# Folding the LoRA product into quantized FFN weights, 512-token tiles, and three normalizations shared with GpSimd

### What is the reference?

```python
def fake_quant_weight(w, bits=BITS):          # bits = 8
    qmax = 2.0 ** (bits - 1) - 1
    scale = jnp.max(jnp.abs(w)) / qmax
    wq = jnp.clip(jnp.round(w / scale), -qmax - 1, qmax) * scale
    return w + jax.lax.stop_gradient(wq - w)

def qat_lora_linear(x, W, b, A, B):           # LoRA rank 16, SCALING = 2
    base = jnp.einsum('bsi,oi->bso', x, fake_quant_weight(W)) + b
    lora = jnp.einsum('bsr,or->bso', jnp.einsum('bsi,ri->bsr', x, A), B)
    return base + SCALING * lora

h = qat_lora_linear(hidden_states, W_fc, b_fc, A_fc, B_fc)       # 1024 -> 4096
h = jax.nn.gelu(h, approximate=False)
h = qat_lora_linear(h, W_proj, b_proj, A_proj, B_proj)           # 4096 -> 1024

x = x + attn0(layernorm(x)); x = x + ffn0(layernorm(x))
x = x + attn1(layernorm(x)); x = x + ffn1(layernorm(x))
```

### Which lines change?

The LoRA product is computed once per weight and added to the quantized weight. For W_fc, TensorE adds A·B to the integers (through an identity matmul) and ScalarE writes the sum back; for W_proj, TensorE makes A·B and VectorE adds it. The pieces of A come by small loads on GpSimd's queue through two slots. The K=16 matmuls and the two x·A steps are gone from the tiles. The tile is 512 tokens, so there are four. In three normalizations (the first two, and the one before the last block) a quarter of the normalizing products goes to GpSimd. Buffers are moved to suit: W_proj's stream and the residual share a two-slot ring.

```diff
-    FT = 256
+    FT = min(512, T)
...
-            for kk in range(KT):
+            for kk in (0, 1, 2, 4, 5, 6):
...
+        def xh2_g(g):
+            for kk in (3, 7):
+                for n in range(NT):
+                    sl = slice(n * NSZ, (n + 1) * NSZ)
+                    g.tensor_sub(SCR[3][:], Hr[kk][:, sl], EX[0][:, sl])
+                    g.chain()
+                    g.tensor_mul(XBF[kk][:, sl], SCR[3][:], EX[1][:, sl])
+                    g.chain()
...
+        aring = Ring(k, [ASL[0:16, 0:128], ASL[0:16, 128:256]],
+                     ["ar0", "ar1"], issue_eng="gpsimd")
...
+        def merge_chunk(kk, c, dst, bs_ap, a_hbm, qv_tok, first, evac,
+                        bs_tok, merged):
+            asl, atok = aring.load(ali[0],
+                                   a_hbm[0:16, kk * 128:(kk + 1) * 128])
+            for h in range(2):
+                b = abk[0] % 4
...
+                if evac == "s":
...
+                        t.matmul(PB[b][:], asl, bgr, start=True, stop=False)
+                        t.matmul(PB[b][:], IDN[:], dgr, start=False,
+                                 stop=True)
...
+                        s.activation(dgr, PB[b][:], AF.Copy)
...
+                else:
...
+                        t.matmul(PB[b][:], asl, bgr, start=True, stop=True)
...
+                        v.scalar_tensor_tensor(dgr, PB[b][:], 1.0,
+                                               dgr, OP.mult, OP.add)
...
+            aring.release(ali[0], ("tensor", k.snap("tensor")))
...
         pass2(WFCT, [(kk, c) for c in range(4) for kk in range(8)],
...
+        for (kk, c, qv_tok) in fcq:
+            merge_chunk(kk, c, fc_dst, BSF, AFC, qv_tok, fc_first, "s",
+                        bsf_tok, fcm_ready)
...
+        ring2 = Ring(k, [SC[:, 0:1024], SC[:, 1024:2048]], ["qp0", "qp1"],
+                     issue_eng="sync", free=[ring2_free, ring2_free])
...
         for tt in range(NFT):
...
-            def mxa(t, tsl=tsl):
...
                         for kk in range(KT):
                             t.matmul(PB[bs + gi][:, 0:FT], wfc_sl(kk, m),
                                      XBF[kk][:, tsl], start=(kk == 0),
-                                     stop=False)
-                        t.matmul(PB[bs + gi][:, 0:FT], bpf_sl(m), XA,
-                                 start=False, stop=True)
+                                     stop=(kk == KT - 1))
...
-            def mxa2(t):
...
+            if tt == 0:
+                pr_first = [True]
+                for (kk, c, qv_tok) in prq:
+                    merge_chunk(kk, c, pr_dst, BSP, APR, qv_tok,
+                                pr_first, "v", bsp_tok, prm)
+                prm_toks = list(prm.values())
             for g in range(2):
...
                         for kk in range(32):
                             t.matmul(PB[bs + gi][:, 0:FT],
                                      wpr_sl(kk)[:, mo * 128:(mo + 1) * 128],
-                                     hm_sl(kk), start=(kk == 0), stop=False)
-                        t.matmul(PB[bs + gi][:, 0:FT], bpp_sl(mo), XA2,
-                                 start=False, stop=True)
+                                     hm_sl(kk), start=(kk == 0),
+                                     stop=(kk == 31))
...
-                eng = "vector"
+                eng = "vector" if li4 % 4 != 3 else "gpsimd"
```

More of the change, by code:

```diff
@@ L198, in build @@
     WFCT = din("WFCT", [D, 4096]); WPRT = din("WPRT", [4096, D])
-    AFCT = din("AFCT", [D, 16]); BFCT = din("BFCT", [16, 4096])
-    APRT = din("APRT", [4096, 16]); BPRT = din("BPRT", [16, D])
+    AFC = din("AFC", [16, D]); BFCT = din("BFCT", [16, 4096])
+    APR = din("APR", [16, 4096]); BPRT = din("BPRT", [16, D])
     WKT = din("WKT", [D, D]); WVT = din("WVT", [D, D])
@@ L204, in build @@
     SM_IN = din("SM", [128, 120])
+    IDNI = din("IDNI", [128, 128])
     spk = "ExternalOutput" if debug else "Internal"
@@ L223, in build @@
     ONESB = nc.alloc_sbuf_tensor("ONESB", [128, 128], BF16)
-    AFCB = nc.alloc_sbuf_tensor("AFCB", [128, 128], BF16)
-    ONE1 = nc.alloc_sbuf_tensor("ONE1", [1, 128], F32)
+    IDN = nc.alloc_sbuf_tensor("IDN", [128, 128], BF16)
+    ASL = nc.alloc_sbuf_tensor("ASL", [16, 256], BF16)
     ABACK = nc.alloc_sbuf_tensor("ABACK", [128, 8], F32)
@@ L248, in build @@
                    "at0", "at1", "rr0", "rr1", "rr2", "rr3",
-                   "ob0", "ob1", "ob2", "ob3"):
+                   "ob0", "ob1", "ob2", "ob3",
+                   "qp0", "qp1", "ar0", "ar1"):
             k.chan(cn)
-        for wn in ("wz", "wh", "afcb", "aprb", "bfc", "bpr",
+        for wn in ("wz", "wh", "afcb", "aprb", "bfc", "bpr", "idn",
                    "wk", "wv", "wr", "wo", "fw1", "fa1", "fa2"):
@@ L438, in p0v @@
             v.memset(ONESB[:], 1.0)
-            v.memset(ONE1[:], 1.0)
             v.memset(ABACK[:], 0.0)
@@ L462, in build @@
         smalls_s = ("scalar", k.snap("scalar"))
+        gdma("idn", IDN[:], IDNI)
         gdma("wz", w8_out(Hf[4]), w8_in(WZ, 0))
@@ L467, in build @@
         gdma("wh", w8_out(Hf[7]), w8_in(WH, 1))
-        gdma("afcb", AFCB[:].rearrange("p (a c) -> p a c", a=8),
-             AFCT.rearrange("(a p) c -> p a c", p=128))
         def ln1_tok(kk, n):
@@ L479, in build @@
         xhat_tok = {}
-        k.dep(["vector"], at=tmax(ln1_rows))
+        k.dep(["vector", "gpsimd"], at=tmax(ln1_rows))
         def xh_v(v):
-            for kk in range(KT):
+            for kk in (0, 1, 2, 4, 5, 6):
                 for n in range(NT):
@@ L490, in build, with xh_g @@
         k.V(xh_v)
-        xhat_all = [("vector", k.snap("vector"))]
+        def xh_g(g):
+            for kk in (3, 7):
+                for n in range(NT):
+                    sl = slice(n * NSZ, (n + 1) * NSZ)
+                    g.tensor_sub(SCR[3][:], Xr[kk][:, sl], EX[0][:, sl])
+                    g.chain()
+                    g.tensor_mul(XBF[kk][:, sl], SCR[3][:], EX[1][:, sl])
+                    g.chain()
+                xhat_tok[kk] = ("gpsimd", k.ch["gpsimd"].val)
+        k.G(xh_g)
+        xhat_all = [("vector", k.snap("vector")), ("gpsimd", k.snap("gpsimd"))]
         for pair, ch in ((0, "spx01"), (2, "spx23"), (4, "spx45")):
@@ L633, in build @@
         mloop_T = ("tensor", k.snap("tensor"))
-        MXT = EXf[3][0:32, 1024:1056]
-        MXT2 = EXf[3][0:32, 1056:1088]
         def pass1_fin(fcol, qcol, bank, vtok):
-            k.dep(["gpsimd"], at=tmax(vtok, ("tensor", k.snap("tensor"))))
+            k.dep(["gpsimd"], at=tmax(vtok))
             def tree(g, fcol=fcol):
@@ L644, in pass1_fin, with onev @@
             k.G(tree)
-            k.dep(["tensor"], ["gpsimd"])
+            ONE1R = SC[0:1, 2048:2176]
+            def onev(v):
+                v.memset(ONE1R, 1.0)
+                v.mark()
+            k.V(onev)
+            k.dep(["tensor"], ["gpsimd", "vector"])
             def bcm(t, bank=bank):
                 bank_wait(t, [bank])
-                t.matmul(PB[bank][:, 0:1], ONE1[:], MX[0:1, 13:14],
+                t.matmul(PB[bank][:, 0:1], ONE1R, MX[0:1, 13:14],
                          start=True, stop=True)
@@ L702, in cmb @@
                         e.tensor_add(Hr[m][:, sl], tmp[:], slot)
-                        comb_done[(m, n)] = ("vector", e.mark())
+                        comb_done[(m, n)] = (eng, e.mark())
                     k.V(cmb)
@@ L749, in build @@
         xh2_tok = {}
-        k.dep(["vector"], at=tmax(ln2_rows))
+        k.dep(["vector", "gpsimd"], at=tmax(ln2_rows))
         def xh2_v(v):
-            for kk in range(KT):
+            for kk in (0, 1, 2, 4, 5, 6):
                 for n in range(NT):
@@ L760, in build @@
         k.V(xh2_v)
-        xh2_all = [("vector", k.snap("vector"))]
+        def xh2_g(g):
+            for kk in (3, 7):
+                for n in range(NT):
+                    sl = slice(n * NSZ, (n + 1) * NSZ)
+                    g.tensor_sub(SCR[3][:], Hr[kk][:, sl], EX[0][:, sl])
+                    g.chain()
+                    g.tensor_mul(XBF[kk][:, sl], SCR[3][:], EX[1][:, sl])
+                    g.chain()
+                xh2_tok[kk] = ("gpsimd", k.ch["gpsimd"].val)
+        k.G(xh2_g)
+        xh2_all = [("vector", k.snap("vector")), ("gpsimd", k.snap("gpsimd"))]
         gdma("bfc", bc16(EXf[2])[0:16, 0:4096], BFCT,
@@ L766, in build @@
              max_dma_last_dim=8192)
[L767 to L776, removed]
+        BSF = bc16(EXf[2])[0:16, 0:4096]
+        gdma("bpr", bc16(SC)[0:16, 4096:5120], BPRT,
+             gate=[("vector", k.snap("vector")),
+                   ("tensor", k.snap("tensor"))])
@@ new lines, in build, with bsf_s, bsp_s @@
+        BSP = bc16(SC)[0:16, 4096:5120]
+        k.dep(["scalar"], at=tmax(("gd_bfc", 16), qfc_tok))
+        def bsf_s(s):
+            s.activation(BSF, BSF, AF.Copy, scale=QS[0:16, 4:5])
+            s.mark()
+        k.S(bsf_s)
+        bsf_tok = ("scalar", k.snap("scalar"))
```

(187 more changed lines are left out.)

### What did one profiled run look like?

One profiled execution on the slowest core, in us unless ns is written; L12 is line 12 of the kernel. 1 busy time (PEld: TensorE's weight loads), 2 busy tenths in 40 slices (PEclk: granted clock), 3 DMA queues, 4 the chain that ended last, 5 costly groups with the idle time before them and its releaser, 6 DMA issues.

```text
span 3128.6 us, 23186 instructions; the slowest of 8 cores (3098.1 to 3128.6 us)
## 1 busy us (share of the span) xinstructions
PE 1421.1 (45%) x7364; PEld 718.8 (23%) x7364; DVE 1430.5 (46%) x1741; ACT 630.4 (20%) x826; POOL 177.0 (6%) x116
## 2 busy tenths in 40 slices
PE   3054423030122068778787843036315545130885
PEld 0021100000111046555565530012102211000332
DVE  3766667887899920000000004755575421016222
ACT  0033320000111012332233300024404500060002
POOL 0000000300000000000000000330040000130000
PEclk9987765555565589988898975567758866555997
DMA  7233330510433310000000046110010024833015
GB/s 176 81 81 111 118 107 16 134 52 0 91 108 108 107 36 19 12 25 28 28 11 18 28 76 164 34 34 1 1 40 1 0 71 99 147 100 107 1 33 169
DMA packets 86039, 201.14 MB, mean 64 GB/s; under 512 B 13424, under 2 KB 29808, under 8 KB 83104
## 3 DMA queue, kind: packets, MB, share of 16 engines
q1 hardware_dynamic: 69168, 165.77, 18.5%
q0 software_dynamic: 14736, 19.20, 4.1%
q10 hardware_dynamic: 2016, 14.68, 1.3%
HBM read 178.97 MB, written 39.85 MB: 70 GB/s over the span
## 4 chain that ended last, share of the span: by engine, by line
DVE 36%; PE 23%; DMA 20%; ACT 10%; issue 8%; SPq 1%; DVEq 1%; POOL 1%; ACTq 0%; POOLq 0%
PE PB L38 23%; DVE SC L38 13%; DVE X L38 9%; DMA E<-SP 7%; DVE E L38 5%; DMA SC<-SP 5%; ACT L38 5%; DVE XB L38 3%; DMA AT<-SP 3%; DVE H L38 3%; ACT SC L38 3%; ACT X L38 2%; DVE AT L38 2%; DMA E<-WPRT 2%; DVE MX L38 2%
## 5 line engine op out<-in xcount | busy, mean ns | idle before, releaser
L38 ACT ACT_TABLE_LOAD x223 | 286.1, 1283 | 2483.5 <-PE PB L38 1178.7
L38 PE MATMUL PB<-XB,X 128*128 128x256 bf16 (+1 forms) x2304 | 355.7, 304 | 309.4 <-DVE X L38 121.4
L38 PE MATMUL PB<-E,H 128*128 128x256 bf16 (+1 forms) x2176 | 288.4, 293 | 198.8 <-DVE H L38 135.3
L38 DVE TENSOR_SCALAR SC<-PB,QS,SMT 128x256 f32<-128x256 f32 x64 | 34.8, 544 | 707.8 <-PE PB L38 490.1
L38 PE MATMUL PB<-XB,H 128*128 128x512 bf16 x896 | 233.2, 420 | 261.5 <-DVE X L38 153.8
L38 PEld LDWEIGHTS PB<-XB,X 128*128 128x128 bf16 x2304 | 217.3, 103 | 410.1 <-issue 334.1
L38 PE MATMUL PB<-X,H 128*128 128x512 bf16 x512 | 147.7, 460 | 325.1 <-ACT SC L38 116.3
L38 PE MATMUL PB<-SC,ONESB 128*128 128x512 bf16 x320 | 161.9, 609 | 293.1 <-DVE SC L38 176.4
L38 PEld LDWEIGHTS PB<-E,H 128*128 128x128 bf16 x2176 | 214.8, 101 | 264.2 <-issue 230.5
L38 PEld LDWEIGHTS PB<-XB,H 128*128 128x128 bf16 x896 | 90.9, 105 | 404.2 <-issue 329.4
L38 PEld LDWEIGHTS PB<-X,H 128*128 128x128 bf16 x512 | 57.1, 114 | 416.1 <-issue 379.5
(11 more groups left out here) (130 smaller groups left out, 1752.7 us busy)
## 6 DMA issues: line engine op xcount, KB each, us to landing
AT<-WFCT SPq DMA_DIRECT2D x32, 512.0 KB, 4.3
E<-WFCT SPq DMA_DIRECT2D x32, 512.0 KB, 4.4
AT<-WPRT SPq DMA_DIRECT2D x32, 512.0 KB, 3.3
E<-WPRT SPq DMA_DIRECT2D x32, 512.0 KB, 3.4
AT<-SP SPq DMA_DIRECT2D x32, 512.0 KB, 3.7
E<-SP SPq DMA_DIRECT2D x32, 512.0 KB, 3.7
E<-SP SPq DMA_DIRECT2D x56, 256.0 KB, 5.6
X<-XT SPq DMA_DIRECT2D x2, 4096.0 KB, 30.5
```

Source lines behind the costliest of these rows:

```text
L38: ins = f(*args, **kw)
```

### How long did it take before?

| | before |
|---|---|
| time, median (2 runs) | 3138.12 us (3133.18 to 3143.06) |
| profiled execution's own time | 3130.11 us |
| span shown by the profile (core 7) | 3128.6 us |
| VectorE busy | 1430.5 us (46%) |
| TensorE busy | 1421.1 us (45%) |
| ScalarE busy / GpSimd busy | 630.4 us / 177.0 us |
| TensorE clock granted, mean (core 7) | 0.728 of full |

### What did the forecast say?

VectorE's quantization was taken to bound the kernel until 1107 us, then TensorE. Behind quantization, 75 (merge) + 57 (first tile's W_proj) + 399 (three tiles) = 531 us against 737, 206 less, gave 2930 us, range 2870 to 2995.

### Did it help?

Faster: a run takes 6.1% less time than it did.

| | before | after |
|---|---|---|
| time, median | 3134.89 us (10 runs) | 2943.26 us (11 runs) |
| ratio to before | | 0.9386 (95% interval 0.9363 to 0.9408) |
| span of core 7 | 3128.6 us | 2937.7 us |

The kernel is 6% faster; on core 7 the span is 190.9 us shorter.

What follows compares the result with a forecast made beforehand.

Steps and rivals of the forecast that it cites:

- the stretch behind quantization: From 1107 us to the FFN's end, where TensorE sets the pace: 531 us forecast against 737, 206 us less.
- Quantization stays the same and ends at 1107 us: First part of the kernel, bound by VectorE quantizing without a pause: unchanged, its end kept at 1107 us.
- The merge of W_proj costs 75 us and lies on the path: Behind quantization: 64 VectorE additions fed by small loads, 2.3 us a chunk, 75 us, and TensorE waits for all.
- The merge of W_fc costs nothing: Before quantization ends: merging W_fc runs under the quantization and adds no time.
- A tile of 512 takes 133 us, 113 of streaming and 20 of waits: FFN tiles: 16 units of 7.08 us plus estimated handovers and bank waits, against 200 us before for as many tokens.
- Sharing the normalizations with GpSimd changes nothing: Normalizations: GpSimd's quarter taken as nothing either way, since VectorE and GpSimd slow each other.
- It would be slower if the denser matmul stream were granted half clock: Behind the merge: throttling doubles 396 us of streaming, kernel about 3330 us; chance of ending slower 0.02.
- Streaming per token hardly gets cheaper with 512 columns: TensorE in the tiles: 32 matmuls of 512 columns take 7.08 us, hardly cheaper per token.

### Why the prediction held, and where it was off

The forecast was 2930 us, from 206 us less than before; the measured time is 2943.26 us against 3134.89, and on core 7 (one of the eight, read in both traces) the span lost 190.9 us.

**The main cause.** The forecast put the gain into the stretch behind quantization, in which TensorE sets the pace, and it lies there: that stretch fell from 736.9 to 476.2 us on core 7, and 72.0 us were added before it. Two changes made the stretch shorter, and two more kernels, the changed one with the tile put back to 256 and the changed one with the LoRA steps put back into the tiles, separate them (time that TensorE needs for 256 tokens, and the kernel's time):

| | LoRA steps in the tiles | LoRA folded into the weights |
|---|---|---|
| tile of 256 | 100.5 us; 3134.9 us (before) | 83.6 us; 3091.1 us |
| tile of 512 | 82.2 us; 3021.4 us | 69.5 us; 2943.3 us (after) |

The upper left cell has no merge and no sharing with GpSimd; the three others have both. So with LoRA folded, the tile of 512 is worth 148 us; at 512, having no LoRA steps in the tiles is worth 78 us, of which 77 are three tiles of 25.5 us. The first is the larger, and 140 us of it lie in the stretch (616.0 us with the tile of 256, from 1181.07 to the weight load at 1797.06 on core 6; 476.2 us with 512). It is made of three things. First, about 26 us a tile that do not shrink with the tile (waiting for evictions, for the last GELU, handovers, a slow restart) are paid behind the first tile seven times with 256 tokens and three times with 512: about 100 us less. Second, the first tile's W_fc part runs while VectorE still quantizes, and a tile of 512 hides 256 more tokens there, 29 us of streaming (8 groups of 3.67 us); TensorE's wait for the quantized W_proj is 27 us shorter for it, 87.61 us against 114.28. Third, some 10 us come from streaming that is 4% cheaper per token. The remaining 8 of the 148 us were not traced.

The folding alone, at 256 tokens, gained only 44 us: it saves 118 us in the tiles (seven times 16.9) and pays 68 us of merging first, with quantization ending about 4 us later. By the code it also makes the room: at 512 tokens the GELU output fills the buffer in which the B rows of W_fc lay.

**Quantization stays the same and ends at 1107 us.** Nearly: it ended about 4 us later. The two shared normalizations ahead of it took 1.4 us longer each (VectorE's part of the second went from 50.8 to 52.3 us), and with all normalizations back on VectorE quantization ended 3.7 us earlier.

**The merge of W_proj costs 75 us and lies on the path.** It took 68.2 us on core 7, and without it the kernel took 2877.0 us, 66 less. The forecast took as pace the loop of the small loads of A through their two slots: 4.6 us for two chunks, 3.3 of them for a load, a price read from a load of 128 KB. That loop does set the pace for much of the merge; the timeline after, core 5:

```profile
1116.23 0.58 PE L38 MATMUL PB<-SC,ASL 16*128 16x512 bf16 x1 [0.87 <-DMA ASL<-APR]
...
1118.32 0.48 POOL L67 DMA_DIRECT2D ASL<-APR  x1 [1.94 <-PE PB L38]
...
1120.48 0.58 PE L38 MATMUL PB<-SC,ASL 16*128 16x512 bf16 x1 [0.82 <-DMA ASL<-APR]
...
1124.73 0.58 PE L38 MATMUL PB<-SC,ASL 16*128 16x512 bf16 x1 [0.84 <-DMA ASL<-APR]
```

Two chunks come every 4.25 us there, 68 us for 32: the first chunk's two matmuls take 1.6 us, the slot's next load is issued 0.5 us later, and 2.2 us after that its matmul starts (the loads of 4 KB landed in 1.7 us). So the load was priced too long and the rest too short, and the two errors partly cancel. A second loop is nearly as long: TensorE was granted half clock (0.50 from 1112 to 1178 us), a matmul takes 0.58 us with a handover of 0.36, and 64 of them would take 60 us. Where TensorE does not wait for a load, that one sets the pace: on core 7 it waited for loads 11 times, 10 us in all. That faster loads alone would save about 8 us is an estimate from these two sums; no run tried it.

**The merge of W_fc costs nothing.** Borne out: TensorE was done with it and with the first tile's W_fc part, and then waited 87.61 us for W_proj to be quantized.

**A tile of 512 takes 133 us, 113 of streaming and 20 of waits.** This is the term that was mis-sized: 139.0 us, 112 of streaming and 27 of waits and slow restarts. The wait for evictions alone was 12.8 us a tile. Each eviction's load of the residual is issued behind the store of the one before, so the four evictions of the last group take over 5 us each, while TensorE has one group of 7 us to go on with. At three tiles the 6 us are 18 us. The sum missed by 15 in all (206 us less forecast, 190.9 measured on core 7): the other deviations nearly cancel, with the merge 7 us shorter than priced, the end of quantization 4 us later, the first W_proj part 2 us longer and the rest of the kernel 2 us shorter.

After that wait TensorE also restarts slowly. Granted clock on core 5 at one boundary (columns: stretch, its length, busy us and instructions of PE, PEld, DVE, ACT, POOL, then clock, DMA share, GB/s):

```profile
1236.50:1243.40 6.90, 6.90 (x32) 2.94 (x31) 2.39 (x4) 0.00 (x0) 0.00 (x0) 1.00 0.26 78
1243.60:1254.90 11.30, 0.00 (x0) 0.00 (x0) 3.00 (x4) 4.03 (x5) 0.00 (x0) 0.61 0.31 93
1255.00:1259.60 4.60, 4.60 (x11) 1.58 (x12) 0.00 (x0) 0.00 (x0) 0.00 (x0) 0.50 0.35 114
1260.00:1264.00 4.00, 4.00 (x20) 1.80 (x19) 0.00 (x0) 0.00 (x0) 0.00 (x0) 1.00 0.00 0
```

The first matmuls behind the idle 11.3 us run at the lower of the two levels (1.2 GHz), 11 of them in 4.6 us; then 20 take 4.0 us at the upper (2.4 GHz).

**Sharing the normalizations with GpSimd changes nothing.** Off, by a little, since it costs time: with all products on VectorE the median was 2928.9 us, 14 less. The intervals of the two overlap, but the traces point the same way on all eight cores, and on core 7 TensorE's wait before the last block was 9.9 us shorter and quantization ended 3.7 us earlier. A VectorE product took 1.56 us beside GpSimd and 0.69 alone, one of each engine every 1.7 us. The Trainium skill, "SBUF — State Buffer", section "SBUF: two separate sides", says that VectorE and GpSimd share one port pair by an exclusive lock, which a VectorE operation with two SBUF inputs takes too when the GpSimd operation reads SBUF. The trace agrees in so far as the products of the two engines start in strict alternation at these times; the lock itself is not seen in it.

**It would be slower if the denser matmul stream were granted half clock.** It was not: the mean clock from 1179 to 1655 us was 0.93, against 0.90 in the kernel before from 1107 to 1844.

**Streaming per token hardly gets cheaper with 512 columns.** Borne out: 32 matmuls of 256 columns took 3.67 us (0.229 us for 512 columns) and 32 of 512 took 7.08 (0.221 us), 4% less, at a granted clock of 1.00. The Trainium skill, "TensorE: Matmul & The Clock Gate", section "Back-to-back issue gap", gives a sustained 131 ns for 512 columns. The trace does not show it, and its 221 ns decide.

### What carries over to other kernels?

Before choosing a tile, list what is paid once per tile whatever its size, and count also what of the first tile hides under the stage before: here both together gave 140 us, and the removal of the arithmetic 77 us at 512 tokens and 118 at 256. Work that is folded into weights is not free when its last step waits for those weights: place it where the path has slack, as the W_fc merge was and the W_proj merge was not. A second engine that slows the busy one while both run may take work without taking time off: a quarter of the products moved to GpSimd here, and by the medians the kernel lost 14 us by it.

### What did the hardware show that was not expected?

- A K=16 matmul of 512 columns (16 rows of weights in place of 128) costs more than one with K=128 in the same accumulation: a group of 36 with four of them takes 8.67 us against 7.08 for 32, 0.40 us each, where the others take 0.221. At 256 columns it is 4.83 against 3.67 us, 0.29 each against 0.115.
- Small loads on GpSimd's queue (4 KB) landed in 1.7 to 1.8 us in the changed kernel, about half of what the 128 KB load on the same queue took (3.2 to 4.2 us on cores 5 and 7 of all kernels).
